# Attention of eight batches at a time: keys instead of queries absorbed, and the order of a group's products changed

## The edit

`A` of a head is now formed as the keys' side by the queries' side, and the projection is of the keys' latents (`kabs`, "absorbed keys"). A unit is two batches (a pair) with eight heads; a group has two halves of eight heads and four pairs each, 8 units again. The queries' latents are the stationary operand of a score matmul, 64 columns wide, one for each batch of the pair: batch 0 writes partitions 0 to 63 of the bank, batch 1 partitions 64 to 127, and 8 heads times 64 keys stream past. The roped queries are stationary too, and roped keys, laid out as two diagonal blocks, stream in 128 columns for each two heads. The mix takes 256 columns at a time. An output product accumulates the eight heads of a half in a single bank, which VectorE adds to the residual after every unit, twice for each pair. The bias of the first product is added behind the latent product. The four rope projections of the second half of heads stand in a row ahead of unit 0's output product, its eight key projections in a row ahead of unit 1's; those of the next group's first half are placed among the output products of units 5 and 6. `Ah` and `Al` are used as before.

```diff
@@ absorb_weights: A is formed from the keys' side
-                    last = nc.tensor.matmul(bank_a[:, cols], upT["q"][:, s, cols], upT["k"][:, s, cols],
+                    last = nc.tensor.matmul(bank_a[:, cols], upT["k"][:, s, cols], upT["q"][:, s, cols],
@@ attention: buffers
+        region = nc.sbuf_base
+        kabs = sb("k_absorbed", [P, HB, GT])
+        half_region = TC * GT * 4
+        cond_h = nc.alloc_sbuf_tensor_at("cond_h", [P, TC, GT], F32R, offset=region)
+        cond_l = nc.alloc_sbuf_tensor_at("cond_l", [P, TC, GT], F32R, offset=region + half_region)
+        kv32, q32 = sb("kv32", [P, GT + C]), sb("q32", [P, GT])
+        lat32 = (kv32[:, 0:GT], q32[:, :])
...
+        bank_p = [bank("bank_p0"), bank("bank_p1")]
+        bank_s = [bank("bank_s0"), bank("bank_s1")]
+        bank_t, bank_o = bank("bank_t"), bank("bank_o")
+        bank_m = [bank("bank_m0"), bank("bank_m1")]
@@ sync: each finished tile goes out by itself, the next group's x_res comes in by tiles
+                    sp.wait_ge(S["x2_ev"], g * STEPS + NPAIR + t + 1)
+                    sp.dma_start(out_d[g, :, t, :], x_res[:, t, :]).then_inc(x2_out[t % 2], 16)
+                    if more and t:
+                        sp.wait_ge(x2_out[(t - 1) % 2], g * 32 + (t - 1) // 2 * 16 + 16)
+                        sp.dma_start(x_res[:, t - 1, :], x_d[g + 1, :, t - 1, :]).then_inc(xres_in[t - 1], 16)
@@ gpsimd
+            def keys_cos(g):
+                pool.wait_ge(S["raw_ev"], g * NR + 1)
+                nc.gpsimd.tensor_tensor(kblk[:, :, :, :],
+                                        raw[:, :].rearrange("p (b t) -> p b t", b=GB).unsqueeze(2).to_broadcast([P, GB, 2, C]),
+                                        K.parts["cosk"].rearrange("p (h t) -> p h t", h=2).unsqueeze(1).to_broadcast(
+                                            [P, GB, 2, C]), ALU.mult).then_inc(S["cos_ev"], 1)
@@ scalar
+            def q_raw(g, u):
+                act.wait_ge(S["qr_mm"], g * NU + u + 1)
+                act.wait_ge(S["swap_ev"], g * NR + u + 1)
+                act.wait_ge(S["cos_ev"], g * NR + u + 1)
+                nc.scalar.activation(raw[:, :], bank_p[u % 2][:, :], ACT.Identity, bias=K["bC"][:, u:u + 1]
+                                     ).then_inc(S["raw_ev"], 1)
+            def keys_absorbed(g, h):
+                act.wait_ge(S["ka_mm"], g * NH + h + 1)
+                nc.scalar.copy(kabs[:, h % HB, :], bank_p[h % 2][:, :]).then_inc(S["ka_ev"], 1)
@@ vector
+            def queries_rope(g, u):
+                r = g * NR + 1 + u
+                turn(r, K.parts["sinq"][:, u * C:(u + 1) * C])
+                dve.wait_ge(S["cos_ev"], r + 1)
+                nc.vector.tensor_tensor(q_rope[:, u % UB, :], q_rope[:, u % UB, :], swapped[:, :], ALU.add
+                                        ).then_inc(S["rope_done"], 1)
...
-            def x2_tile(g, t):
-
-                dve.wait_ge(S["xres_biased"], g * NPAIR + t + 1)
-                dve.wait_ge(S["wz_mm"], g * NPAIR + t + 1)
-                nc.vector.tensor_tensor(x_res[:, t, :], bank_o[t][:, :], x_res[:, t, :],
+            def x2_tile(g, i):
+                t = i % NPAIR
+                if i < NPAIR:
+                    dve.wait_ge(S["xres_biased"], g * NPAIR + t + 1)
+                dve.wait_ge(S["wz_mm"], g * STEPS + i + 1)
+                nc.vector.tensor_tensor(x_res[:, t, :], bank_o[:, :], x_res[:, t, :],
                                         ALU.add).then_inc(S["x2_ev"], 1)
@@ tensor
             def kv_tokens(g):
+                pe.wait_ge(S["wrap_ev"], g + 1)
+                for k in range(2):
+                    pe.wait_ge(S["ka_ev"], g * NH + HB - 1 + k)
+                    for n in range(4):
+                        b = 4 * k + n
+                        last = nc.tensor.transpose(bank_p[k][:, n * P:(n + 1) * P], kv32[:, b * C:b * C + P],
+                                                   K.parts["ident"])
...
+            def keys_absorbed(g, h):
+                if h % HB < 2:
+                    pe.wait_ge(S["raw_ev"], g * NR + h // HB * UB + 4 + h % HB)
+                else:
+                    pe.wait_ge(S["ka_ev"], g * NH + h - 1)
+                cols = slice(h * P, (h + 1) * P)
+                split_product(nc, bank_p[h % 2][:, :], [((W["Ah"][:, cols], W["Al"][:, cols]),
+                                                         (lat_h[:, 0, :], lat_l[:, 0, :]))]
+                              ).then_inc(S["ka_mm"], 1)
...
+            def scores(g, i, first=False):
+                hb, n = i // NPAIR, i % NPAIR
+                if n == 0:
+                    pe.wait_ge(S["ka_ev"], g * NH + HB * (hb + 1))
+                    pe.wait_ge(S["rope_done"], g * NR + 1 + UB * (hb + 1))
+                if not first:
+                    pe.wait_ge(S["score_ev"], g * STEPS + i - 1)
+                half = [slice(j * C, (j + 1) * C) for j in range(2)]
+                tok = [slice((2 * n + j) * C, (2 * n + j + 1) * C) for j in range(2)]
+                for j in range(2):
+                    nc.tensor.matmul(bank_s[i % 2][half[j], :], q32[:, tok[j]], kabs[:, :, tok[j]],
+                                     start=True, stop=False)
+                for u in range(UB):
+                    for j in range(2):
+                        last = nc.tensor.matmul(bank_s[i % 2][half[j], u * P:(u + 1) * P], q_rope[:, u, tok[j]],
+                                                kblk[:, 2 * n + j, :, :].rearrange("p h t -> p (h t)"),
+                                                start=False, stop=u == UB - 1)
+                last.then_inc(S["s_mm"], 1)
...
+            def mix(g, i):
+                n = i % NPAIR
+                if i == 0:
+                    pe.wait_ge(S["kvt_ev"], g * 2 + 2)
+                pe.wait_ge(S["pt_ev"], g * STEPS + i + 1)
+                pe.wait_ge(S["mix0_lo"], g * STEPS + i)
+                pe.wait_ge(S["mix1_lo"], g * STEPS + i)
                 last = {}
+                for j in range(2):
+                    for h in range(2):
+                        rows = slice(h * C, (h + 1) * C)
+                        toks = slice(j * C, (j + 1) * C)
+                        last[h] = nc.tensor.matmul(bank_m[h][:, :].rearrange("p (u q) -> p u q", u=UB)[:, :, toks],
+                                                   kv_tok[rows, (2 * n + j - h) % GB, :], probT[rows, :, toks],
+                                                   start=True, stop=True)
+                last[0].then_inc(S["mix0_mm"], 1)
+                last[1].then_inc(S["mix1_mm"], 1)
+            def wz(g, i, heads):
+                hb = i // NPAIR
+                for k in heads:
+                    h, u = k // UB, k % UB
+                    if k == 0:
+                        pe.wait_ge(S["mix0_lo"], g * STEPS + i + 1)
+                        pe.wait_ge(S["x2_ev"], g * STEPS + i)
+                    if k == UB:
+                        pe.wait_ge(S["mix1_lo"], g * STEPS + i + 1)
+                    head = HB * hb + 2 * u + h
+                    last = split_product(nc, bank_o[:, :], [((mix_h[:, i % 2, h, u, :], mix_l[:, i % 2, h, u, :]),
+                                                             (W["Mh"][:, head, :], W["Ml"][:, head, :]))],
+                                         start=k == 0, stop=k == HB - 1)
+                    if k == HB - 1:
+                        last.then_inc(S["wz_mm"], 1)
@@ tensor: body of a group, the new order (the old one is in the listing above)
                 prob_transpose(g, 0)
+                scores(g, 2)
+                mix(g, 0)
+                prob_transpose(g, 1)
+                scores(g, 3)
+                mix(g, 1)
+                for u in range(UB):
+                    q_rope_mm(g, UB + u)
+                wz(g, 0, range(HB))
+                prob_transpose(g, 2)
+                mix(g, 2)
+                for h in range(HB, NH):
+                    keys_absorbed(g, h)
+                wz(g, 1, range(HB))
+                scores(g, 4)
+                prob_transpose(g, 3)
+                scores(g, 5)
+                wz(g, 2, range(HB))
+                mix(g, 3)
+                wz(g, 3, range(HB))
+                prob_transpose(g, 4)
+                scores(g, 6)
+                mix(g, 4)
+                if more:
+                    bias_rows(g + 1)
+                prob_transpose(g, 5)
+                scores(g, 7)
+                mix(g, 5)
+                if more:
+                    cond(g + 1, 0)
+                    wz(g, 4, (0, ))
+                    cond(g + 1, 1)
+                    wz(g, 4, (1, 2))
+                    cond(g + 1, 2)
+                    wz(g, 4, (3, 4))
+                    cond(g + 1, 3)
+                    wz(g, 4, (5, 6, 7))
+                    latent(g + 1, 0)
+                    latent(g + 1, 1)
+                    prob_transpose(g, 6)
+                    wz(g, 5, (0, 1, 2))
+                    mix(g, 6)
+                    wz(g, 5, (3, ))
```

(249 more changed lines are left out.)

532 lines of the change are left out of this document (180 added, 352 removed).

## What the kernel has to compute

```python
h = x @ WA + bA;  kv_lat, q_lat = split(h, 2)            # (b, 64, 128) each
kRt = rope(h @ WB + bB)                                  # (b, 64, 64), one for all heads
qRt = rope(h @ WC + bC)                                  # (b, 64, 16 heads, 64)
q, k, v = q_lat @ WUQ, kv_lat @ WUK, kv_lat @ WUV        # 16 heads of 128
scores = (q @ k.T + qRt @ kRt.T) * 192 ** -0.5           # causal, softmax over keys
out = x_in + softmax(scores) @ v @ WZ + bZ
```

## The kernel as it stood

| | kernel before |
|---|---|
| median of three runs | 2028.1 us |
| span of the profiled execution | 2027.3 us (the fastest of the timed runs: 2027.82 us) |
| TensorE busy, whole span | 1936.4 us, 96% |
| TensorE busy, 50 to 1045 us (attention) | 979.93 us of 995.00, granted clock 1.00 |
| VectorE busy, 244 to 388 us | 87.54 us of 144.00 |
| ScalarE, GpSimd busy, same stretch | 45.41 and 40.17 us |
| first ScalarE evacuation of a group's latents | first group 57.1 us, eighth 920.2 us: a period of (920.2 - 57.1) / 7 = 123.3 us |
| rope steps of one unit, mean of one | ScalarE `rope_raw` 688 ns, VectorE shuffle 747 ns, product with sine 1042 ns, two half additions 953 ns each |
| one softmax half: `score`, `rmax`, `score - rmax`, `prob`, `rsum` | 690, 686, 692, 634, 676 ns |

### One profiled run, no edit

How to read it: one execution, slowest core, us unless ns; L and a number is a source line. 1 busy time by engine, 2 the same in 40 slices (tenths; PEclk the granted TensorE clock), 3 DMA queues, 4 the chain that set the end, 5 groups by cost and what they waited for, 6 DMA issues and landing times. The chain is left out here.

```text
span 2027.3 us, 29249 instructions
## 1 busy us (share of the span) xinstructions
PE 1936.4 (96%) x10616; PEld 1601.5 (79%) x10616; DVE 944.1 (47%) x1604; ACT 627.5 (31%) x1088; POOL 735.3 (36%) x541
## 2 busy tenths in 40 slices
PE   6999999999999999999979997999999999999996
PEld 4788888888888888888867776787877878787875
DVE  4664656556475654747532386323323232323311
ACT  4323323233232323323212311333323333333321
POOL 2222222322223222232200003557565665657563
PEclk9999999999999999999989999899999999999998
DMA  6000101000010100101032212404312330322011
GB/s 244 21 1 16 47 0 62 0 32 30 0 62 0 62 0 0 62 0 63 1 83 93 94 68 71 168 0 128 88 32 41 124 78 5 103 98 47 0 21 21
DMA packets 68646, 104.88 MB, mean 52 GB/s; under 512 B 11904, under 2 KB 29056, under 8 KB 68608
## 3 DMA queue, kind: packets, MB, share of 16 engines
q1 hardware_dynamic: 49024, 77.69, 11.0%
q0 software_dynamic: 7168, 16.78, 4.3%
q10 hardware_dynamic: 12416, 9.88, 1.6%
HBM read 79.18 MB, written 25.17 MB: 51 GB/s over the span
## 5 line engine op out<-in xcount | busy, mean ns | idle before, releaser
L1721 DVE CAST hh<-hid 128x512 fp32r<-128x512 f32 x128 | 72.5, 567 | 483.0 <-ACT hid L1666 479.9
L396 POOL TENSOR_TENSOR rope_cos<-rope_raw,table_attend 128x512 f32<-128x512 f32 x72 | 93.2, 1295 | 454.2 <-ACT rope_raw L459 425.3
L1596 POOL TENSOR_TENSOR w1l<-w_raw,w1h 128x512 fp32r<-128x512 f32 x112 | 179.3, 1601 | 163.9 <-ACT w1h L1658 154.7
L95 PE MATMUL e_h<-xh,w1h 128*128 (+1 forms) x512 | 204.2, 399 | 14.8 <-POOL w1l L1596 13.4
L95 PE MATMUL bank_o<-Mh,mix_h 128*128 128x512 f32 x512 | 210.8, 412 | 0.0
L97 PE MATMUL e_h<-xh,w1l 128*128 (+1 forms) x512 | 202.5, 395 | 0.0
L96 PE MATMUL e_h<-xl,w1h 128*128 (+1 forms) x512 | 202.4, 395 | 0.0
L97 PE MATMUL bank_o<-Mh,mix_l 128*128 128x512 f32 x512 | 201.8, 394 | 0.0
L96 PE MATMUL bank_o<-Ml,mix_h 128*128 128x512 f32 x512 | 201.7, 394 | 0.0
L95 PE MATMUL e_y<-w2h,hh 128*128 128x512 f32 x512 | 200.1, 391 | 0.4 <-DVE hl L1723 0.4
L97 PE MATMUL e_y<-w2h,hl 128*128 128x512 f32 x512 | 199.3, 389 | 0.0
(11 more groups left out here) (297 smaller groups left out, 4047.6 us busy)
## 6 DMA issues: line engine op xcount, KB each, us to landing
w_raw<-in_W_dram SPq DMA_DIRECT2D x56, 512.0 KB, 4.2
stage<-in_x_dram SPq DMA_DIRECT2D x8, 1024.0 KB, 7.2
x_res<-in_x_dram SPq DMA_DIRECT2D x8, 1024.0 KB, 5.0
out_dram<-x_res SPq DMA_DIRECT2D x32, 256.0 KB, 2.0
flat_dram<-flat_sb ACTq DMA_DIRECT2D x32, 256.0 KB, 2.0
rows<-out_dram SPq DMA_DIRECT2D x4, 1024.0 KB, 5.5
x_odd<-out_dram SPq DMA_DIRECT2D x4, 1024.0 KB, 6.2
stage<-in_W_dram SPq DMA_DIRECT2D x8, 512.0 KB
```

The lines of the kernel that those rows point to most:

```text
L95: nc.tensor.matmul(out, ah, bh, start=start and n == 0, stop=False)
L396: nc.gpsimd.tensor_tensor(by_cos[:, :].rearrange("p (b t) -> p b t", b=GB), v, cos.unsqueeze(1).to_broadcast([P, GB, C]), ALU.mult).then_i ...
L1596: nc.gpsimd.tensor_tensor(w1l[:, k, :, :], w1_at(pair, chunk), w1h[:, k, :, :].bitcast(F32), ALU.subtract).then_inc(S["w1_lo"], 1)
L1721: nc.vector.tensor_copy(hh[:, k, :], hid[:, k, :]).then_inc(S["h_hi"], 1)
```

## A guess before measuring

TensorE, busy 979.93 of 995.00 us, was taken as the limit. Scores save 14 us a group, less 0.4 for transposes and about 6 for gaps: 7.5 us for 8 groups, 60 us, less some 3 for the start: 1971 us, range 1948 to 2035.

## On the chip

About level: a run takes 0.28% less time than it did.

| | before | after |
|---|---|---|
| median of 20 runs | 2027.98 us | 2023.44 us (2019.21 to 2026.62) |
| span of the profiled execution | 2027.3 us | 2021.9 us |
| TensorE busy, whole span | 1936.4 us, 96% | 1867.4 us, 92% |
| TensorE busy, 50 to 1045 us | 979.93 us | 911.71 us |
| a group, mean of the last six full ones | 123.14 us | 121.75 us |

The ratio is 0.9972, 95% interval 0.9964 to 0.9979: faster by 0.28%, where 2.8% had been forecast. A group is counted from one ScalarE split of the queries' latents to the next.

The account below looks back on a forecast made before the run.

Parts of the forecast that it names:

- only TensorE's work, or gaps in it, could move the end: Whole changed stretch: TensorE is the limit, busy 979.93 of 995.00 us at full clock; VectorE has about 40% free.
- the score matmuls of two batches run together on two column halves: Scores on TensorE: column halves overlap as row halves do, 1.75 us a unit instead of 3.49, giving 14 us a group.
- About 6 us a group for gaps: TensorE: about 6 us a group taken back for waits at rope projections, the single output bank and unit 3's output product.
- The sum of 7.5 us a group: Each of 8 groups: 7.5 us saved, from 14 us on scores less 0.4 for doubled latent transposes and about 6 for gaps.
- Some 3 us for a longer start: Start of the kernel: some 3 us longer, taken off the 60 us saved in 8 groups.
- The reason given for the first gap: Four rope projections in a row: one every 1.4 us, while the loop through the single raw buffer needs 2.3 us.
- the other gaps named: Output products: the single bank must be emptied before the next; unit 3's waits for a mix and its two splittings.
- The way to a slower kernel: Scores on TensorE: column halves run one after the other, gain vanishes, gaps stay, 8 x 4 us or so, 2060 us; slower 0.16.

## Review

### Why the prediction failed on the size

The main cause: the cheaper scores saved TensorE 12.8 us in each group of 123.1 us, and it lost 11.4 of them again. 7.4 us are more idle time (8.4 instead of 0.94 us in a group, 6.0 of it waiting for ScalarE to take rope projections out of their banks), and behind these waits its clock stood at half, which lost another 1.7 or 3.4 us. With the same work in another order on TensorE and ScalarE, and one addition moved on VectorE, the kernel took 1969.92 us instead of 2023.44.

- That only TensorE's work, or gaps in it, could move the end: right as far as it went. Reordering alone moved the end by 54 us. But TensorE's clock belongs beside the two: ten useless matmuls put into its longest wait made the kernel faster.
- That the score matmuls of two batches run together on two column halves, 1.75 us a unit: right. It took 1.89 us; with the same instructions ordered batch by batch it took 3.23 us, and the kernel 2087.5 us. The Trainium skill, "TensorE: Matmul & The Clock Gate", Part 3, states that matmuls on different column tiles overlap and gives 2.38 times for three tiles; these two traces agree that they overlap, with 3.23 / 1.89 = 1.7 times for two. The saving was 12.8 us a group, not 14.
- "About 6 us a group for gaps": this term failed. The gaps themselves came to 7.4 us more than before. The clock behind them was left out altogether: after 2.47 us of idle time it stood at 0.52 for about 3 us, where matmuls start 0.43 us apart instead of 0.23. Each stretch of 3.4 us at half clock loses 1.7 us, and four of the six full groups had two of them, the others one, a mean of (2 x 3.4 + 1.7) / 3 = 2.8 us a group. With the wait of 2.5 us filled by ten unread matmuls the kernel took 2014.20 us, 9 us less.
- The sum of 7.5 us a group (14 from the scores, less 6 for gaps and 0.4 for doubled transposes) became 123.14 - 121.75 = 1.4: 1.2 us less from the scores, 1.4 us more idle, 2.8 us of clock, and 0.7 us not accounted for one by one. That a wait costs a little more than its idle time was not in the sum: from 348.05 to 350.90 us two starts lie 2.62 us further apart than the usual 0.23, for 2.47 us of idle time.
- "Some 3 us for a longer start": this term had no row behind it and was too small. Eight groups at 1.4 us make 11 us, and the median fell by 4.5, so the first and last groups gave back some 6.6 us. No run takes this apart.
- The reason given for the first gap was a rope loop of 2.3 us. The loop exists and took 352.32 - 350.18 = 2.1 us where nothing else stood in it, but it does not explain the largest gap. There the first rope evacuation came 3 us late, because ScalarE's program has unit 3's exponential ahead of it, and that stood 3.10 us for VectorE. The next distances between rope evacuations were 2.8 and 4.0 us, longer than the loop, since VectorE's softmax sum (0.9 us with its reciprocal) and GpSimd's scaling of the probabilities and bias (1.04 and 1.74 us) stand between rope steps in their programs. With work put between the projections on TensorE alone the wait moved to a mix (2013.46 us); with the mix's evacuation moved ahead of the last rope evacuation on ScalarE too it vanished (1985.84 us). That the exponential holds up the first evacuation is read from the trace; no run moved it.
- Of the other gaps named, the wait of unit 3's output product for the mix's splitting came, with 1.4 us a group; a wait for the single output bank to be emptied did not come in the full group looked at (295.77 to 418.27 us).
- The way to a slower kernel, column halves one after the other, did not occur. What it would have cost, the kernel ordered batch by batch shows: 2087.5 us, more than the 2060 us given.

Not tried: the exponential or VectorE's copies ahead of it in another place, the wait of 1.4 us for unit 3's split, and a second rope buffer.

### What to carry to other kernels

When work is taken off an engine that is full, check at each handover whether the others deliver at the new pace, in the order their programs hold. In a row of products into two banks, put the first evacuation early in the evacuating engine's program, or other work between the products. Charge an idle stretch of TensorE twice, by its length and by the slower matmuls that can follow it; here these lost nothing, 1.7 or 3.4 us behind waits of the same length.

### What the runs showed of the hardware

In the changed kernel, an idle stretch of 2.5 us in an otherwise full TensorE was followed by about 3.4 us at a granted clock of about 0.5 in six groups of seven; one of 1.4 us alone (ahead of unit 3's output product) was not. A wait of 3.1 us was followed by 3.4 us at half clock in five of seven groups in one order of the program and by nothing in two; in another order five groups had 6.8 us and two 3.4 us. So the length of one wait alone did not fix what followed it.

Two float32 matmuls that write different halves of the partitions of one bank ran side by side: four instructions of 512 columns in 0.91 us, sixteen of 128 in 0.98 us. In batch order, where they mostly ran one after the other, two of 512 columns took 0.91 us and eight of 128 took 0.96 us. So one instruction of 128 columns with 64 stationary ones cost 0.12 us there, hardly more than the 0.11 us that one of 64 columns with 128 stationary ones had cost before the change.
